# Moving the turn of the probabilities ahead of the next scores, with values and outputs one pair later

**Trace summary.** How to read it: one execution, slowest core, us unless ns; L and a number is a source line. 1 busy time by engine, 2 the same in 40 slices (tenths; PEclk the granted TensorE clock), 3 DMA queues, 4 the chain that set the end, 5 groups by cost and what they waited for, 6 DMA issues and landing times.

```text
span 1800.8 us, 59091 instructions
## 1 busy us (share of the span) xinstructions
PE 1702.9 (95%) x18680; PEld 1338.2 (74%) x18680; DVE 1401.0 (78%) x5605; ACT 1323.9 (74%) x4530; POOL 948.0 (53%) x1933
## 2 busy tenths in 40 slices
PE   3999999999999999999999999999999999999985
PEld 2777777777777877777777777777777777777764
DVE  5888887778888778888878887868888878877754
ACT  2677787777778777777777777767778777787853
POOL 2455565555565554556544565545556555555522
PEclk8999999999999999999999999999999999999997
DMA  7100100010010010020010010010010000000000
GB/s 181 37 3 2 50 3 2 18 37 3 3 50 2 2 53 2 2 51 2 2 53 3 2 50 3 2 53 2 2 50 3 2 17 2 2 2 2 2 1 12
DMA packets 52980, 34.69 MB, mean 19 GB/s; under 512 B 21553, under 2 KB 50097, under 8 KB 51889
## 3 DMA queue, kind: packets, MB, share of 16 engines
q1 hardware_dynamic: 52656, 30.64, 6.2%
HBM read 30.11 MB, written 0.52 MB: 17 GB/s over the span
## 4 chain that ended last, share of the span: by engine, by line
PE 80%; DVE 8%; ACT 6%; issue 5%; POOL 1%; DMA 0%; DVEq 0%; ACTq 0%; SPq 0%; POOLq 0%
PE proj L571 18%; PE scores L509 16%; PE turned L549 12%; PE q_ps L534 10%; PE out_ps L590 8%; PE proj L615 5%; ACT probs L774 4%; PE proj L644 3%; PE proj L639 2%; DVE scores L895 2%; PE proj L606 2%; DVE q_lo L916 1%; ACT q_hi L793 1%; DVE min_u L895 1%; PE proj L624 1%
## 5 line engine op out<-in xcount | busy, mean ns | idle before, releaser
L1150 POOL TENSOR_SCALAR probs<-probs,row_inv 128x256 f32<-128x256 f32 x1536 | 738.9, 494 | 733.2 <-DVE row_inv L905 730.8
L774 ACT ACTIVATE probs<-scores,min_u 128x256 f32<-128x256 f32 x1536 | 718.3, 479 | 257.1 <-DVE min_u L895 252.2
L895 DVE CUSTOM_DVE_ANT_0 scores<-scores,neg_self 128x256 f32<-128x256 f32 x768 | 307.0, 451 | 81.2 <-PE scores L509 77.5
L895 DVE CUSTOM_DVE_ANT_0 scores<-scores,neg_cross 128x256 f32<-128x256 f32 x768 | 304.2, 454 | 49.3 <-PE scores L509 46.4
L774 ACT ACTIVATION_READ_ACCUMULATOR probs<-scores,min_u 128x1 f32 x1536 | 321.8, 210 | 0.0
L549 PE MATMUL turned<-ident,probs 64*128 64x64 f32 x6144 | 285.6, 230 | 10.1 <-POOL probs L1150 8.3
L549 PEld LDWEIGHTS turned<-ident,probs 64*128 64x128 f32 x6144 | 228.6, 139 | 61.2 <-issue 14.2
L910 DVE COPY probsT<-turned 128x512 f32<-128x512 f32 x384 | 261.1, 680 | 2.3 <-PE turned L549 2.3
L916 DVE TENSOR_TENSOR q_lo<-q_ps,q_hi 128x256 fp32r<-128x256 f32 (+1 forms) x384 | 213.2, 555 | 62.0 <-ACT q_hi L793 46.9
L782 ACT ACTIVATE probsT<-turned 128x512 f32<-128x512 f32 x384 | 237.7, 619 | 0.0
L895 DVE DVE_READ_ACCUMULATOR2_ANT min_u<- 128x1 f32 x1536 | 217.0, 141 | 0.0
(11 more groups left out here) (182 smaller groups left out, 3289.9 us busy)
## 6 DMA issues: line engine op xcount, KB each, us to landing
w_qkv<-in_sa_kv SPq DMA_DIRECT2D x6, 1024.0 KB, 6.1
w_qkv<-in_sa_q SPq DMA_DIRECT2D x6, 512.0 KB, 3.7
w_o<-in_sa_ow SPq DMA_DIRECT2D x6, 512.0 KB, 4.1
cw<-in_ca_qT SPq DMA_DIRECT2D x6, 512.0 KB, 6.3
cw<-in_ca_ow SPq DMA_DIRECT2D x6, 512.0 KB, 7.2
cw<-in_ca_kvT SPq DMA_DIRECT2D x24, 128.0 KB, 4.4
w_up<-in_ff_w SPq DMA_DIRECT2D x6, 256.0 KB, 2.8
w_down<-in_ff_w SPq DMA_DIRECT2D x6, 256.0 KB, 3.2
```

The source lines that it names most:

```text
L774: e = nc.scalar.activation(probs[:, slot, r, :], scores[:, score_bank(s, j), r, :], ACT.Exp, bias=min_u[:, slot, r:r + 1], scale=-1.0, acc ...
L895: d = nc.vector.tensor_tensor_reduce(out=scores[:, score_bank(s, j), r, :], in0=scores[:, score_bank(s, j), r, :], in1=neg_cross[:, b, :] ...
L1150: g = nc.gpsimd.tensor_scalar(probs[:, slot, r, :], probs[:, slot, r, :], row_inv[:, slot, r:r + 1], 1.0, ALU.mult, ALU.mult)
```

**Starting point.**

| | before |
|---|---|
| median of 3 runs | 1806.38 us (1805.8 to 1810.73) |
| the profiled execution's own time | 1802.59 us |
| its span in the trace | 1800.8 us |
| busy: PE, PEld, DVE, ACT, POOL | 95%, 74%, 78%, 74%, 53% |
| granted TensorE clock, mean over the span | 0.983 of full speed |
| PE busy from 320 to 600 us | 272.13 of 280 us |
| PE busy from 1760 to 1801 us | 22.79 of 41 us |
| chain that ended last: PE, DVE, ACT, issue | 80%, 8%, 6%, 5% |

**Reference program.**

```python
def _mha(s, t, kv_w, q_w, o_w, o_b, mask):
    kv = s @ kv_w
    k, v = jnp.split(kv, 2, axis=-1)
    q = t @ q_w
    k, v, q = (_heads(k), _heads(v), _heads(q))
    scores = jnp.einsum('bhqd,bhkd->bhqk', q, k) * D ** (-0.5)
    scores = jnp.where(mask[:, None] == 0, jnp.float32(-1000000000.0), scores)
    attn = jax.nn.softmax(scores, axis=-1)
    o = jnp.einsum('bhqk,bhkd->bhqd', attn, v)
    o = o.transpose(0, 2, 1, 3).reshape(t.shape[0], t.shape[1], H * D)
    return o @ o_w + o_b

def step(t, p):
    skv, sq, sow, sob, ckv, cq, cow, cob, w1, b1, w2, b2, pg, pb = p
    tn = _ln(t, norm_g, norm_b)
    t = _mha(tn, tn, skv, sq, sow, sob, tgt_mask) + t
    tn = _ln(t, norm_g, norm_b)
    t = _mha(src, tn, ckv, cq, cow, cob, src_mask) + t
    tn = _ln(t, pg, pb)
    t = t + (jax.nn.relu(tn @ w1 + b1) @ w2 + b2)
    return (t, None)
```

**Modification.** In the list of TensorE a step now opens with the turn of pair s-1, before the scores of s+1; it ends with the output of pair s-3 and the values product of pair s-2. ACT takes the attention result of s-3 and its half of the turned probabilities of s-1 at the start of a step, and DVE takes its half of s-1 before its first shift. Segment borders (`CUT`), residual places and waits move by one step with it. No arithmetic is added or removed.

```diff
-CUT = PAIRS
+CUT = PAIRS + 1
...
-        end = PAIRS * (b + 1) + 1
+        end = PAIRS * (b + 1) + 2
         out.append(("norm_cross", b, 0, end + 2, end + 3))
...
                 wait(pe, att_taken, seg.pair(s))
-                wait(pe, proj_taken, seg.taken(seg.plan.values(), s + 2))
+                wait(pe, proj_taken, seg.taken(seg.plan.values(), s + 3))
...
-                return seg.pair(min(s, STEPS + 1) if final else s) - 1
+                return seg.pair(min(s, STEPS + 2) if final else s) - 2
 
             def steps(seg, final=False):
                 for s in seg.steps:
+                    if not (final and s > STEPS) and not (seg.plan is WARM and s == STEPS):
+                        pair_turn(seg, s - 1, 0)
+                        pair_turn(seg, s - 1, 1)
                     if not (final and s >= STEPS - 1):
                         pair_scores(seg, s + 1)
                     if s in seg.plan:
                         filler(seg, seg.plan[s], weights_of(seg, s, seg.plan[s]), atts=values_before(seg, s, final))
                     if not (final and s >= STEPS - LEAD):
                         queries(seg, s + LEAD)
+                    if not (final and s > STEPS + 2) and not (seg.plan is WARM and s < STEPS + 3):
+                        output(seg, s - 3)
                     if not (final and s > STEPS + 1) and not (seg.plan is WARM and s < STEPS + 2):
-                        output(seg, s - 2)
-                    if not (final and s >= STEPS):
-                        pair_turn(seg, s, 0)
-                        pair_turn(seg, s, 1)
-                    if not (final and s > STEPS) and not (seg.plan is WARM and s == STEPS):
-                        pair_values(seg, s - 1)
+                        pair_values(seg, s - 2)
...
             def steps(seg, final=False):
                 for s in seg.steps:
+                    if not (final and s > STEPS + 2) and not (seg.plan is WARM and s < STEPS + 3):
+                        take_att(seg, s - 3)
+                    if not (final and s > STEPS) and not (seg.plan is WARM and s == STEPS):
+                        take_turned(seg, s - 1)
                     heads = not (final and s >= STEPS - 1)
...
                     if heads:
                         exps(seg, s + 1, 1)
-                    if not (final and s > STEPS) and not (seg.plan is WARM and s == STEPS):
-                        take_att(seg, s - 1)
-                    if not (final and s >= STEPS):
-                        take_turned(seg, s)
...
                     heads = not (final and s >= STEPS - 1)
-                    turns = not (final and s >= STEPS)
+                    if not (final and s > STEPS) and not (seg.plan is WARM and s == STEPS):
+                        take_turned(seg, s - 1)
                     if heads:
                         shift(seg, s + 1, 0)
...
-                    if turns:
-                        take_turned(seg, s)
                     if heads:
                         invert(seg, s + 1, 1)
```

More of the change, by code:

```diff
@@ L70, in body_fillers @@
             out.append(("v", b, c, first, min(start, CUT + STEPS - 1)))
-        end = PAIRS * (b + 1) + 1
+        end = PAIRS * (b + 1) + 2
         out.append(("norm_cross", b, 0, end + 2, end + 3))
-        end = SELF + PAIRS * (b + 1) + 1
+        end = SELF + PAIRS * (b + 1) + 2
         out.append(("norm_mlp", b, 0, end + 2, end + 2))
@@ L117 @@
 assert len([f for f in LAST.values() if f[0] == "context"]) == 3 * B
-OUTS = {PAIRS * (b + 1) + 1 + (SELF if kind == "cross_out" else 0): (kind, b, 0)
+OUTS = {PAIRS * (b + 1) + 2 + (SELF if kind == "cross_out" else 0): (kind, b, 0)
         for kind in ("self_out", "cross_out") for b in range(B)}
@@ L477, in _ @@
                 load_attw(sp, l + 1)
-                wait_apart(sp, scores_ready, 2 * seg.pair(73), waits_passed)
+                wait_apart(sp, scores_ready, 2 * seg.pair(74), waits_passed)
                 wait_apart(sp, bias_added, seg.adds_before + NORMS, waits_passed)
@@ L720, in values_before @@
             def values_before(seg, s, final):
-                if seg.plan is WARM and s < STEPS + 2:
+                if seg.plan is WARM and s < STEPS + 3:
                     return 0
-                return seg.pair(min(s, STEPS + 1) if final else s) - 1
+                return seg.pair(min(s, STEPS + 2) if final else s) - 2
             def steps(seg, final=False):
                 for s in seg.steps:
+                    if not (final and s > STEPS) and not (seg.plan is WARM and s == STEPS):
+                        pair_turn(seg, s - 1, 0)
+                        pair_turn(seg, s - 1, 1)
                     if not (final and s >= STEPS - 1):
```

**Forecast.** TensorE was taken to bound the six layers, busy 272 of 280 us. From 1806 us, minus 46 (joins), plus 15 (DVE), minus 15 (waits), plus 8 (deeper pipeline) gave 1768 us, 8 times in 10 between 1735 and 1805.

**Outcome.** Slower: a run takes 2.5% more time than it did.

The changed kernel takes 1852.66 us (median; 1846.26 to 1855.61) against 1806.09 us before: a ratio of 1.0249, with a 95% interval of 1.0216 to 1.0282. It is slower by 47 us, where 38 us less was forecast.

What follows compares the result with a forecast made beforehand.

Steps and rivals of the forecast that it cites:

- The price of DVE: Steps where DVE has splits of weights in its list and can go no faster: 15 us of the gain given back.
- The joins of TensorE: Hand-overs between TensorE's stages: one fewer crossing between 128-row and 64-row weights per step, about 0.12 us over 384 steps, saving 46 us.
- a deeper pipeline: Pipeline one step deeper, and folded weights copied twice before the values may write their bank: about 8 us lost.
- The waits of TensorE: Normalisation filler's wait for the attention copy (11.3 us) and turn's wait for POOL's scaling (8.3 us): mostly freed, 15 us gained.
- The way to the other side: Values wait for the filler's copy; late DVE costs 0.2 us in about 150 steps: 30 us, ending at 1836; slower 0.13.

**Why the prediction was wrong.**

The prediction was 1768 us, faster by 38 us; the kernel took 1852.66 us, slower by 47 us.

**The main cause.** The change moved DVE's 0.67 us copy of the turned (transposed) probabilities from ahead of a pair's second inverse (of the row sums) to behind it. DVE executes its list in order, and that inverse waits for ACT's exponentials. Ahead of it, the copy ran in time in which DVE would have waited; behind it, it stands between the inverse and the first shift (mask and row minimum) of the next pair, in a loop from shift through exponentials, inverse and copy to the next shift. In a bare cross step (cross attention, with no piece of other work for TensorE in it) that loop takes 3.81 us, where a step took 3.55 us before. DVE's waits at the inverses rose from 110.3 to 213.2 us, and its waits for scores fell from 123.9 to 17.1 us: TensorE no longer set the pace in these steps. Moving the copy alone in the kernel before, TensorE untouched, cost 40 us (1845.19 against 1805.24 us). Putting the inverse back behind the copy in the changed kernel, with TensorE's new order kept (and one operation of POOL moved along), brought it to 1807.98 us, against 1803.87 us before in the same runs: 4 us of loss instead of 47. Cutting the copy to an eighth, in its new place, which leaves part of the values out, gave 1792.34 us. The loop was read in bare cross steps; that it acts in the other steps too rests on these three runs. The granted clock hardly differs: its mean was 0.979 to 0.981 in the runs with the copy alone moved, and 0.980 to 0.987 in those of the kernel before beside them.

The trace shows the order held: a turn that began at 802.59 us and lasted 0.72 us was over by 803.31 us, and its copy still started only at 804.53 us, behind an inverse that waited 0.49 us. By this the trace agrees with the Trainium skill, which says in "TensorE: Matmul & The Clock Gate" (Architectural detail: the array is 16× 32×32, not 1× 128×128) that "ACT/DVE are strict FIFO".

**The price of DVE: this is the step that failed, and it gave the sign.** The prediction gave back 15 us "for the steps in which DVE, with splits of weights in its list, can go no faster". It looked at how much DVE has to do, and that is unchanged. It did not look at where the moved line stands between DVE's waits, nor follow what the shift, the exponential and the inverse hand to each other from one step to the next. By the run with the inverse put back behind the copy, that is worth some 42 us, and bare cross steps without a split pay it too.

**The joins of TensorE: the step that failed beside it.** A join is the hand-over from one of TensorE's stages to the next. The prediction took the late second pair of scores as the price of going from weights of 128 rows to weights of 64 rows, and counted one crossing of 0.12 us a step, 46 us. A self step that waits for nothing went from 4.62 to 4.47 us, 58 us if every step had it. That the size of a step's saving is near is in part luck: the delay that was read is still there, as between turn and scores, both of 64 rows, the first pair of scores comes 0.21 us before the second (702.47 and 702.68 us), where later ones come at 0.11 to 0.12 us. What got shorter is the turn's hand-over, 0.52 us to the scores instead of 0.64 us to the values. And the saving never reached the time. Joins, waits and a deeper pipeline were forecast at 53 us of gain together; with the inverse put back behind the copy, 4 us of loss were measured, and even with the copy cut to an eighth only 12 us of gain. So of the 85 us between forecast and time, by these runs, some 27 us are the price of DVE (42 us in place of 15) and some 57 us are gains that did not come.

**The waits of TensorE: not freed.** 15 us were to come back, most of two waits of 11.3 and 8.3 us. The normalisation's wait for the attention copy rose to 19.8 us, and the turn's wait for POOL's scaling stayed at 7.2 us. Of the 8 us put down for a deeper pipeline and for folded weights that are copied before the values may write, the values' wait for that copy is 3.3 us; no run shows the rest by itself.

**The way to the other side** that was named, values waiting for the copy of what TensorE made in the same bank before them, exists: their wait for the values' copy by DVE rose from 0.7 to 14.7 us. It was the smaller part: with the inverse put back behind the copy that wait is still 9.2 us, and the loss is down to 4 us.

**What stays open.** With the inverse put back behind the copy, the change costs no more than 0.3%, but the 58 us of the joins do not appear either. In that trace 38 of the 60 bare cross steps have them (3.40 us from shift to shift), yet the 115 bare steps took 424 us in sum, as before the change (425 us), since others grew: ten to 4.05 to 4.11 us, each behind a step with a split of weights, which now stands ahead of the inverse, and four, one in each of four layers, to between 5.6 and 6.0 us. Among TensorE's waits the one for POOL's scaling is 14.2 us (8.3 before), the normalisation's for the attention copy 17.9 us (11.3 before) and the values' for the copy by DVE 9.2 us (0.7 before). These listed rises sum to 21 us; the rest was not followed, and no run separated them or moved the splits.

**What to carry to other kernels.**

When work moves in a list that an engine executes in order, ask what it stands behind now: in front of a wait it can be free, behind the same wait it can be paid in full. Follow the engines' hand-overs from one step round to the next step's same point, and compare that loop with the bottleneck's step, in the lightest step above all. A copy out of a single PSUM buffer has a place bounded from both sides: the next writer of the buffer waits for it, and what stands behind it in the list waits too.

**What the runs showed of the hardware.**

Behind the output projection, a change of the columns alone took TensorE as long as a change of rows and columns. From the output projection (128*128) to the values (128*64) the hand-over takes 0.54 us in the kernel after (704.87 to 705.41 us), and before, from the output projection to the turn (64*64), 0.54 us as well (706.11 to 706.65 us). It is not so everywhere: the turn (64*64) hands over to the scores (64*128), of the same rows, after 0.52 us, and to the values (128*64) after 0.64 us. The Trainium skill states in "TensorEngine Tiling (Array Packing)" (Tiling Modes, Key Properties) that changing the tiling mode, not just the tile, drains the engine. The trace agrees in that the first pair of scores behind the turn still comes 0.21 us before the second, though both stages have 64 rows.

The same wait of DVE at the inverses (213.2 and 224.0 us in total) went with times 60 us apart, 1852.66 us with the full copy behind it and 1792.34 us with an eighth of it: here the total of the wait does not tell what it costs.
